# Joining two of the three pieces of probability times value in a hand-scheduled language-model block

## The chip, the cores and the metric

The kernel runs on one core of one Trainium2 chip. The metric is the device time of one execution in microseconds (us). The core's engines are named as in the profile: PE (TensorE matmul), PEld (TensorE weight loads, which overlap PE), DVE (VectorE), ACT (ScalarE), POOL (GpSimd) and SP (SyncE, which here only issues DMAs). Each engine runs its own stream of instructions in order; the streams meet only at semaphores.

## The reference

`x` is 32 rows of 512 token ids. The block computes, in float32, with C = 256 channels, 16 heads of 16, and an FFN of 1024:

```python
h = take(weight, x)                                  # 50257 x 256 table
h = h + attn(layernorm(h))
h = h + ffn(layernorm(h))

attn: q, k, v = split(x @ W_attn.T)                  # 16 heads of 16
      scores = q @ k.T / 4 + slope[head] * (key - query), -inf where key > query
      y = softmax(scores) @ v;  return y @ W_proj.T
ffn:  relu(x @ tern(W1).T + b1) @ tern(W2).T + b2
      tern(W) = clip(round(W / (mean(|W|) + 1e-5)), -1, 1)
```

## The kernel before

The 32 rows are 32 batches of 512 tokens. Everything of one batch lies in on-chip memory; float32 operands of the matmuls are split in a high and a low part (three parts for q and k), so that one product is several matmuls.

**Software pipeline.** `schedule` (L290 to L293) calls each engine's `iteration(t, par)` for t = 0 to 33, and each iteration walks 40 slots. In iteration t an engine works on four batches at a time: attention of batch t, normalisation, q, k and v of batch t+1, projection and FFN of batch t−1, gathering for batch t+2. The tables at L117 to L140 say in which slot an engine issues which stage: `QK_SLOT` a projection of q and k, `PV_SLOT` probability times value, `X2T_SLOT` the transposes ahead of the FFN, `F1_SLOT` and `F2_SLOT` the eight blocks of FFN-in and FFN-out, `SPREAD_SLOT` the copies of q and k into their scoring layout, `GATHER_SLOT` the gathers, `LN1_STAT_SLOT` and `LN1_SLOT` the first layer norm, `B2_SLOT` the addition of the second bias, `INV_SLOT`, `INV_OUT_SLOT` and `NORM_SLOT` the softmax denominators, `RESIDUAL_SLOT` a load. A slot fixes only the order within an engine's stream; when an instruction runs, semaphores decide.

**Attention.** A batch has 4 groups of 4 heads, a group 10 slots. In slot n PE computes unit n of the transposed scores (`st_unit`, L905, into one of two PSUM banks `st_bank`), ACT exponentiates it into `prob` (`exp_unit`, L567), POOL zeroes what lies in the future (`zero_future`, L452). `prob` has 10 buffers, one for each unit of a group. Row maxima come from a second, untransposed copy of the scores that runs 17 slots ahead (`s_unit`, L927; DVE's `max_unit`, L673); PE transposes them (`max_transpose`, L1039), POOL splits them, ACT casts them (L555), and SP copies them into a row of `q_aug` (`max_out`, L323), so that the transposed scores come out with the maximum subtracted. The first `st_unit` of each group waits for that copy.

**Probability times value.** For each group PE multiplies the probabilities by v (`pv`, L945, 32 columns of weights for each of the four heads side by side) in three pieces: piece 0 is key block 0 (512 queries), piece 1 key blocks 1 and 3 (384 and 128), piece 2 key block 2 (256). Each piece waits for POOL's zeroing of its units and adds one to `pv_mm`. Before the change piece 0 of a group stands in its slot 6, pieces 1 and 2 in slots 0 and 2 of the group after it. `exp_unit` of the next group waits, at its first unit, for piece 0, at its fifth for piece 1, at its ninth for piece 2, as they read the buffers of `prob` that it overwrites:

```python
part = 1 if m < 4 else 2 if m < 8 else 3
if m in (0, 4, 8):
    if g:
        act.wait_ge(pv_mm, upto(b, 12, 3 * (g - 1) + part))
```

**q and k.** Each of four projections (L962) fills a PSUM bank; ACT casts the high part (`split_high`, L549), DVE subtracts it (L711), ACT casts the middle part (`qk_middle`, L571), POOL subtracts again for the low part (`qk_low`, L458), and SP issues six copies (`spread`, L317).

**FFN.** An FFN-in block is eight matmuls into the one bank `ffn_bank` (`ffn_in`, L1013), which waits for both relus of the block before (`f1_relu`, L1008 and L649); then ACT casts the high part (L653), POOL makes the low part (L465), and FFN-out uses both (`ffn_out`, L1033).

## Time and profile before

| | before |
|---|---|
| median of 3 runs | 2094.06 us (2091.97 to 2098.28) |
| profiled execution | 2094.42 us |
| its span | 2092.7 us |
| granted TensorE clock | 0.982 of full speed |
| instructions | 49451 |
| DMA | 195.77 MB, mean 94 GB/s |
| chain of work that ended last | PE 63%, POOL 13%, SP's queue 8%, issue 6%, DMA 5% |

The span is the time from the first to the last instruction of the core in the profiled execution. The steady iterations take about 62 us each, and every one does the same, so a stage's price is read in one of them (here iteration 15, which begins at 997 us) and counted 31 or 32 times. In a timeline row several equal instructions in sequence are one row with a count (x3), from the first start to the last end, and an idle stretch of the engine just before it stands in brackets with what ended it. Matmuls are pipelined, so a row's end lies beyond the start of the next: what a stage costs is read from start to start.

### The profile page before, as it was taken

To read this page: it belongs to the slowest core of one execution; us is meant where nothing else is said; L and a number is where in the kernel's file an instruction comes from. 1 tells how busy PE (TensorE), PEld (TensorE's weight loads), DVE (VectorE), ACT (ScalarE), POOL (GpSimd) and SP (SyncE) were. 2 spreads that over 40 slices of the span, in tenths; PEclk is the share of its full clock that TensorE was granted. 3 is DMA by queue.
4 is the path that set the end of the run, shared out by engine and by line. 5 is a ranking of instruction groups with operands and counts; after the bars stand their busy time and mean duration, and the time that the engine had idled before them with its cause. 6 is when DMAs were issued, how large, how long until landed. Compare 5 with 4: busy or idle time off the path is not lost.

```text
span 2092.7 us, 49451 instructions
## 1 busy us (share of the span) xinstructions
PE 1996.1 (95%) x16562; PEld 1415.8 (68%) x16562; DVE 1525.3 (73%) x5339; ACT 1384.2 (66%) x2762; POOL 1414.5 (68%) x2701
## 2 busy tenths in 40 slices
PE   4789999999999999999999999999999999999996
PEld 3447776667777767767777767677777676777765
DVE  4777777787777777777787777777777778777641
ACT  1457776667677667777666767666777766677762
POOL 3347776676777667777667777667677766777663
PEclk8899999999999999999999999999999999999997
DMA  6332333332333333333333333333323333323310
GB/s 142 75 92 84 96 101 111 91 93 83 92 101 114 104 93 88 87 86 114 106 96 94 89 86 101 111 91 94 94 83 99 113 107 91 94 82 98 92 43 29
DMA packets 190162, 195.77 MB, mean 94 GB/s; under 512 B 44058, under 2 KB 165018, under 8 KB 189850
## 3 DMA queue, kind: packets, MB, share of 16 engines
q1 hardware_dynamic: 182180, 173.45, 29.5%
q0 software_dynamic: 6144, 16.79, 2.7%
q10 hardware_dynamic: 1584, 2.36, 0.6%
q8 instruction: 133, 2.18, 0.4%
q14 instruction: 121, 0.99, 0.2%
HBM read 37.85 MB, written 17.83 MB: 27 GB/s over the span
## 4 chain that ended last, share of the span: by engine, by line
PE 63%; POOL 13%; SPq 8%; issue 6%; DMA 5%; DVE 3%; ACT 1%; POOLq 0%; ACTq 0%; DVEq 0%
PE pv_bank L945 12%; PE st_bank L905 10%; PE acc_bank L1033 9%; PE s_bank L927 9%; PE ffn_bank L1013 7%; SPq L317 7%; PE front_bank L962 5%; PE front_bank L972 4%; POOL h_lo L465 4%; POOL prob L452 3%; POOL parts L458 3%; POOL res L472 2%; DMA q_aug<-m_parts 2%; PE front_bank L953 2%; PE acc_bank L986 1%
## 5 line engine op out<-in xcount | busy, mean ns | idle before, releaser
L673 DVE CUSTOM_DVE_ANT_0 s_bank<-s_bank,mask 128x512 f32<-128x512 f32 (+3 forms) x2048 | 960.8, 511 | 232.4 <-PE s_bank L927 228.3
L567 ACT ACTIVATE prob<-st_bank 128x512 f32<-128x512 f32 x1280 | 734.4, 598 | 231.1 <-PE st_bank L905 224.5
L452 POOL TENSOR_SCALAR_AFFINE_SELECT prob<-prob 128x256 f32<-128x256 f32 (+1 forms) x1280 | 458.3, 368 | 349.0 <-ACT prob L567 342.0
L905 PE MATMUL st_bank<-q_aug,k_aug 112*128 112x128 bf16 (+3 forms) x3584 | 509.0, 247 | 18.6 <-DMA q_aug<-m_parts 18.2
L927 PE MATMUL s_bank<-k_aug,q_aug 102*128 102x512 bf16 (+3 forms) x2048 | 494.1, 302 | 16.4 <-DVE row_max L673 9.2
L905 PEld LDWEIGHTS st_bank<-q_aug,k_aug 112*128 112x128 bf16 (+1 forms) x3584 | 233.1, 98 | 219.4 <-ACT prob L567 99.6
L465 POOL TENSOR_TENSOR h_lo<-h_full,h_hi 128x512 fp32r<-128x512 f32 x256 | 328.1, 1282 | 78.0 <-ACT h_hi L653 77.9
L945 PE MATMUL pv_bank<-prob,v_aug 128*32 128x512 f32 (+3 forms) x4096 | 357.7, 444 | 5.1 <-POOL prob L452 5.1
L1013 PE MATMUL ffn_bank<-x2T_hi,w1T 128*128 128x256 f32 x1024 | 291.6, 317 | 2.4 <-ACT h_full L649 2.0
L673 DVE DVE_READ_ACCUMULATOR2_ANT row_max<- 128x1 f32 x2048 | 284.0, 139 | 0.7
L649 ACT ACTIVATE h_full<-ffn_bank,b_col 128x256 f32<-128x256 f32 x512 | 215.4, 474 | 94.0 <-PE ffn_bank L1013 78.8
L1013 PE MATMUL ffn_bank<-x2T_lo,w1T 128*128 128x256 f32 x1024 | 256.4, 283 | 0.0
L927 PEld LDWEIGHTS s_bank<-k_aug,q_aug 102*128 102x128 bf16 x2048 | 184.4, 99 | 72.8 <-DVE row_max L673 26.7
L1033 PE MATMUL acc_bank<-w2T,h_hi 128*128 128x256 f32 x1024 | 225.8, 302 | 1.0 <-POOL h_lo L465 1.0
L1013 PEld LDWEIGHTS ffn_bank<-x2T_hi,w1T 128*128 128x128 f32 x1024 | 195.2, 191 | 38.5 <-issue 29.4
L1033 PE MATMUL acc_bank<-w2T,h_lo 128*128 128x256 f32 x1024 | 205.0, 282 | 0.0
L1013 PEld LDWEIGHTS ffn_bank<-x2T_lo,w1T 128*128 128x128 f32 x1024 | 196.1, 192 | 3.4
L945 PEld LDWEIGHTS pv_bank<-prob,v_aug 128*32 128x32 f32 x4096 | 94.1, 109 | 145.7 <-issue 110.7
L711 DVE TENSOR_TENSOR qk_rest<-front_bank,parts 128x512 f32<-128x512 f32 x125 | 86.0, 688 | 124.6 <-ACT parts L549 124.5
L458 POOL TENSOR_TENSOR parts<-qk_rest,parts 128x512 bf16<-128x512 f32 x128 | 148.9, 1163 | 38.8 <-ACT parts L571 37.2
L1033 PEld LDWEIGHTS acc_bank<-w2T,h_hi 128*128 128x128 f32 x1024 | 159.2, 190 | 12.8 <-POOL h_lo L465 1.3
L653 ACT CAST h_hi<-h_full 128x512 fp32r<-128x512 f32 x256 | 158.8, 620 | 8.1
(145 smaller groups left out, 2853.0 us busy)
## 6 DMA issues: line engine op xcount, KB each, us to landing
q_aug<-parts SPq DMA_DIRECT2D x384, 128.0 KB, 2.4
k_aug<-parts SPq DMA_DIRECT2D x384, 128.0 KB, 2.8
res<-emb SPq DMA_DIRECT2D x32, 512.0 KB, 5.0
yT<-y_raw SPq DMA_DIRECT2D x128, 128.0 KB
inv_denom<-inv_scratch SPq DMA_DIRECT2D x64, 256.0 KB
out<-res SPq DMA_DIRECT2D x32, 512.0 KB, 2.9
emb<-table,ids POOLq DMA_INDIRECT x128, 2.9
q_aug<-m_parts SPq DMA_DIRECT2D x128, 12.0 KB
```

The costliest lines, as they stand in the source:

```text
L452: pool.affine_select(out=v, in_=v, compare_op=ALU.is_ge, fill=0.0, base=0, pattern=pat, channel_multiplier=-1).then_inc(zero_done, 1)
L458: pool.tensor_tensor(parts[:, n, 2, :], qk_rest[:], parts[:, n, 1, :], ALU.subtract).then_inc(qk_lo, 1)
L465: pool.tensor_tensor(h_lo[:, 2 * u:2 * u + 2, :], h_full[:, n % 2], h_hi[:, 2 * u:2 * u + 2, :], ALU.subtract).then_inc(f1_lo, 1)
L567: act.activation(prob[:, m, :], st_bank[n % 2][:], ACT.Exp).then_inc(exp_done, 1)
L649: act.activation(h_full[:, n % 2, i, :], ffn_bank[:, 256 * i:256 * i + 256], ACT.Relu, bias=b1_col[:, 2 * u + i:2 * u + i + 1]).then_inc(f ...
L653: act.copy(h_hi[:, 2 * u:2 * u + 2, :], h_full[:, n % 2]).then_inc(f1_hi, 1)
L673: ins = dve.tensor_tensor_reduce(bank_cols, bank_cols, mask[:, T - w:T], 1.0, MASKED, ALU.add, ALU.max, row_max[:, g % 2, GH * h + qb:GH * ...
L905: ins = pe.matmul(st_bank[n % 2][:, col + a - q0:col + z - q0], k_aug[0:rows, par, GH * g + h, q0:q0 + P], q_aug[0:rows, par, GH * g + h, ...
L927: ins = pe.matmul(s_bank[n % 2][:, col:col + w], q_aug[0:K_SCORES, bp, GH * g + h, qb * P:qb * P + P], k_aug[0:K_SCORES, bp, GH * g + h, 0 ...
L945: ins = pe.matmul(pv_bank[32 * h:32 * h + 32, q0:T], v_aug[:, par, kb, GH * g + h, :], prob[:, unit, col:col + T - q0], start=(kb == 0), s ...
L1013: ins = pe.matmul(ffn_bank[:, 256 * i:256 * i + 256], w1T[:, c, P * f:P * f + P], xx[:, c, 256 * half:256 * half + 256], start=(k == 0), s ...
L1033: ins = pe.matmul(acc_bank[:, C * j:C * j + C], hh[:, f, P * j:P * j + P], w2T[:, f, :], start=first, stop=last, skip_group_check=True)
```

## The change

Piece 0 of a group moves from the group's slot 6 to slot 0 of the next group, just ahead of piece 1. The loop now walks the pieces of a slot, and slots 0 to 4 of a group belong to the group before. Eleven other tables get other slots. No instruction is added or removed on any engine.

```diff
-QK_SLOT = {9: 0, 11: 1, 18: 2, 22: 3}
+QK_SLOT = {9: 0, 11: 1, 17: 2, 23: 3}
...
-PV_SLOT = {6: 0, 0: 1, 2: 2}
+PV_SLOT = {0: (0, 1), 2: (2,)}
...
-X2T_SLOT = {18: 0, 20: 1}
-F1_SLOT = {21: 0, 23: 1, 25: 2, 26: 3, 28: 4, 33: 5, 34: 6, 37: 7}
-F2_SLOT = {3: 7, 24: 0, 26: 1, 29: 2, 33: 3, 35: 4, 38: 5, 39: 6}
+X2T_SLOT = {19: 0, 22: 1}
+F1_SLOT = {21: 0, 23: 1, 24: 2, 26: 3, 28: 4, 33: 5, 34: 6, 38: 7}
+F2_SLOT = {3: 7, 24: 0, 26: 1, 28: 2, 33: 3, 35: 4, 36: 5, 39: 6}
...
-INV_SLOT = {5: 1, 24: 0}
-INV_OUT_SLOT = {5: 1, 29: 0}
-NORM_SLOT = {11: 1, 34: 0}
-SPREAD_SLOT = {11: 0, 12: 1, 22: 2, 26: 3}
+INV_SLOT = {6: 1, 25: 0}
+INV_OUT_SLOT = {7: 1, 28: 0}
+NORM_SLOT = {12: 1, 35: 0}
+SPREAD_SLOT = {11: 0, 12: 1, 19: 2, 25: 3}
...
-B2_SLOT = {24: 0, 30: 1}
+B2_SLOT = {26: 0, 29: 1}
...
-RESIDUAL_SLOT = 9
-GATHER_SLOT = {16: 0, 17: 1, 23: 2, 24: 3}
-LN1_STAT_SLOT = {31: 0, 32: 1}
-LN1_SLOT = {35: (0, 1), 37: (2, 3)}
+RESIDUAL_SLOT = 11
+GATHER_SLOT = {16: 0, 19: 1, 23: 2, 24: 3}
+LN1_STAT_SLOT = {26: 0, 31: 1}
+LN1_SLOT = {35: (0, 1), 39: (2, 3)}
...
                     if slot % 10 in PV_SLOT:
-                        part = PV_SLOT[slot % 10]
-                        g = slot // 10 - (part > 0)
+                        g = slot // 10 - (slot % 10 < 5)
                         b, bp = (t, par) if g >= 0 else (t - 1, 1 - par)
                         if present(b):
-                            pv(b, bp, g % 4, part)
+                            for part in PV_SLOT[slot % 10]:
+                                pv(b, bp, g % 4, part)
```

PE, slots 6 and 10 of an iteration (rows with − stand only in the order before, rows with + only in the one now; a name is the tile written, then the tiles read, then rows x columns):

```order
 L905 MATMUL st_bank<-q_aug,k_aug 128x128
 L927 MATMUL s_bank<-k_aug,q_aug 128x512
-L945 MATMUL pv_bank<-prob,v_aug 32x512 x4
 L905 MATMUL st_bank<-q_aug,k_aug 128x128
 L905 MATMUL st_bank<-q_aug,k_aug 128x256
...
 L927 MATMUL s_bank<-k_aug,q_aug 128x384
 L927 MATMUL s_bank<-k_aug,q_aug 128x128
+L945 MATMUL pv_bank<-prob,v_aug 32x512 x4
 L945 MATMUL pv_bank<-prob,v_aug 32x384 x4
 L945 MATMUL pv_bank<-prob,v_aug 32x128 x4
```

Piece 0 has left its place between a score and the next transposed score, and stands at the head of piece 1's block.

PE, slots 23 to 25, with the semaphores waited for. Before, from the end of the FFN-in block of slot 23 to the start of that of slot 25:

```order
L1013 MATMUL ffn_bank<-x2T_lo,w1T 128x256
L905 MATMUL st_bank<-q_aug,k_aug 128x128 [waits exp_done]
L905 MATMUL st_bank<-q_aug,k_aug 128x256
L905 MATMUL st_bank<-q_aug,k_aug 128x128
L927 MATMUL s_bank<-k_aug,q_aug 128x512 [waits s_max]
L1039 MATMUL front_bank<-ident,m_cols 48x128 [waits m_step,qk_r]
L1033 MATMUL acc_bank<-w2T,h_hi 128x256 [waits x2t_lo,f1_lo]
L1033 MATMUL acc_bank<-w2T,h_hi 128x256
L1033 MATMUL acc_bank<-w2T,h_lo 128x256 x2
L1033 MATMUL acc_bank<-w2T,h_hi 128x256 x2
L1033 MATMUL acc_bank<-w2T,h_lo 128x256 x2
...
L1013 MATMUL ffn_bank<-x2T_hi,w1T 128x256 [waits f1_relu,x2t_lo]
```

Now:

```order
L1013 MATMUL ffn_bank<-x2T_lo,w1T 128x256
L905 MATMUL st_bank<-q_aug,k_aug 128x128 [waits exp_done]
L905 MATMUL st_bank<-q_aug,k_aug 128x256
L905 MATMUL st_bank<-q_aug,k_aug 128x128
L927 MATMUL s_bank<-k_aug,q_aug 128x512 [waits s_max]
L1039 MATMUL front_bank<-ident,m_cols 48x128 [waits m_step,qk_r]
L1013 MATMUL ffn_bank<-x2T_hi,w1T 128x256 [waits f1_relu,x2t_lo]
...
L1033 MATMUL acc_bank<-w2T,h_hi 128x256 [waits x2t_lo,f1_lo]
```

The third FFN-in block, which waits for the relus of the one before, has come from slot 25 to the place ahead of slot 24's FFN-out.

ACT, slots 8 to 11, the same rows before and now; what `pv_mm` stands for in them has moved on PE:

```order
L567 ACTIVATE prob<-st_bank 128x512 [waits pv_mm,st_mm]
L567 ACTIVATE prob<-st_bank 128x512 [waits st_mm]
L549 CAST parts<-front_bank 128x512 [waits qk_mm,aug_in0]
L567 ACTIVATE prob<-st_bank 128x512 [waits pv_mm,st_mm]
L571 CAST parts<-qk_rest 128x512 [waits qk_r]
L567 ACTIVATE prob<-st_bank 128x512 [waits st_mm]
```

The second exp that waits for `pv_mm` is slot 10's: it needs piece 0 of the group before, and the cast of qk's middle part is queued behind it.

## Rows read from the trace of the kernel before

**Rows 1.** The page's busy time by engine: us, share of the span, instructions.

```profile
PE 1996.1 (95%) x16562; PEld 1415.8 (68%) x16562; DVE 1525.3 (73%) x5339; ACT 1384.2 (66%) x2762; POOL 1414.5 (68%) x2701
```

**Rows 2.** Waits of PE: us in total, times, longest us.

```profile
PE st_bank L905 <- DMA q_aug<-m_parts: 18.2, 17, 1.7
...
PE pv_bank L945 <- POOL prob L452: 5.1, 31, 0.3
```

**Rows 3.** Timeline of PE, batch 15, slots 6 to 10: start, us, instruction.

```profile
1005.56 0.38 PE L927 MATMUL s_bank<-k_aug,q_aug 102*128 102x512 bf16 x1
1005.87 1.06 PE L945 MATMUL pv_bank<-prob,v_aug 128*32 128x512 f32 x8
1006.87 0.40 PE L905 MATMUL st_bank<-q_aug,k_aug 112*128 112x128 bf16 x3
...
1009.07 0.38 PE L927 MATMUL s_bank<-k_aug,q_aug 102*128 102x384 bf16 x2
1009.29 0.39 PE L905 MATMUL st_bank<-q_aug,k_aug 112*128 112x128 bf16 x4
...
1010.95 0.39 PE L962 MATMUL front_bank<-xT_hi,wqk_lo 128*128 128x512 f32 x1
1011.18 0.39 PE L905 MATMUL st_bank<-q_aug,k_aug 112*128 112x128 bf16 x2
...
1011.72 1.07 PE L945 MATMUL pv_bank<-prob,v_aug 128*32 128x384 f32 x16
1012.73 0.39 PE L905 MATMUL st_bank<-q_aug,k_aug 112*128 112x128 bf16 x2
```

**Rows 4.** Timeline of PE's weight loads inside slot 10's block.

```profile
1012.07 0.13 PEld L945 LDWEIGHTS pv_bank<-prob,v_aug 128*32 128x32 f32 x4 [0.19 <-issue]
1012.39 0.13 PEld L945 LDWEIGHTS pv_bank<-prob,v_aug 128*32 128x32 f32 x4 [0.19 <-issue]
```

**Rows 5.** Timeline of PE, slots 19 to 24.

```profile
1025.52 0.38 PE L927 MATMUL s_bank<-k_aug,q_aug 102*128 102x384 bf16 x2
1025.94 0.40 PE L905 MATMUL st_bank<-q_aug,k_aug 112*128 112x128 bf16 x2
...
1029.38 0.40 PE L905 MATMUL st_bank<-q_aug,k_aug 112*128 112x128 bf16 x2
...
1030.50 0.50 PE L962 MATMUL front_bank<-xT_hi,wqk_hi 128*128 128x512 f32 x1
...
1031.99 0.40 PE L905 MATMUL st_bank<-q_aug,k_aug 112*128 112x128 bf16 x2
...
1033.41 0.40 PE L905 MATMUL st_bank<-q_aug,k_aug 112*128 112x128 bf16 x3
...
1034.12 0.50 PE L1033 MATMUL acc_bank<-w2T,h_hi 128*128 128x256 f32 x2
```

**Rows 6.** Timeline of ACT, slots 10 and 11.

```profile
1011.43 0.58 ACT L549 CAST parts<-front_bank 128x512 bf16<-128x512 f32 x1 [0.82 <-PE front_bank L962]
1011.91 0.60 ACT L567 ACTIVATE prob<-st_bank 128x512 f32<-128x512 f32 x1
1012.77 0.62 ACT L571 CAST parts<-qk_rest 128x512 bf16<-128x512 f32 x1 [0.26 <-DVE qk_rest L711]
```

**Rows 7.** Timeline of POOL, slot 11.

```profile
1013.47 1.17 POOL L458 TENSOR_TENSOR parts<-qk_rest,parts 128x512 bf16<-128x512 f32 x1 [0.60 <-ACT parts L571]
```

**Rows 8.** Timeline of SP, from slot 11 on: DMA issues.

```profile
1014.66 3.85 SPq L317 DMA_DIRECT2D q_aug<-parts  x6
...
1023.83 0.77 SPq L323 DMA_DIRECT2D q_aug<-m_parts  x1
```

**Rows 9.** Timeline of ACT, slot 21: relus of an FFN-in block.

```profile
1029.58 0.84 ACT L649 ACTIVATE h_full<-ffn_bank,b_col 128x256 f32<-128x256 f32 x2 [0.25 <-PE ffn_bank L1013]
```

**Rows 10.** Timeline of POOL, slot 24: the last gather's issue.

```profile
1038.27 0.97 POOL L438 DMA_INDIRECT emb<-table,ids  x1 [0.17 <-issue]
```

**Rows 11.** The page's DMA issues: count, KB each, us to landing.

```profile
emb<-table,ids POOLq DMA_INDIRECT x128, 2.9
```

## The prediction

> **What bounds the kernel.** I read the busy time first, then what TensorE (PE) waits for, then the instructions around each stage that moves. PE is busy 1996.1 of 2092.7 us; the next engine, DVE, 1525.3 [rows 1]. So PE's stream is the bound, and a change can act in two ways: it shortens what PE executes, or it moves a wait that PE meets. In the view of waits the largest repeated one is the transposed score (L905) that waits for the row maxima `m_parts` in `q_aug`: 18.2 us in 17 places, 1.7 at the longest; the pieces of P·V (L945) wait for POOL's zeroing 31 times, 5.1 us in all [rows 2]. The sum below goes against the profiled execution's own 2094.42 us (span 2092.7), which stands 0.4 us over the median of the three runs, 2094.06. About 0.3%, 6.3 us, is what a measurement of this kernel can tell from no change.
>
> **Term 1, the joined block.** In slot 6 the score starts at 1005.56, piece 0 at 1005.87, and the next transposed score at 1006.87: 1.31 us from score to transposed score. Without a piece between them the step is 0.22 (1009.07 to 1009.29), so piece 0 alone costs 1.31 − 0.22 = 1.09 [rows 3]. In slot 10 the block of piece 1 shows what a pass costs inside a block: 384 columns take 0.35 for the first pass of the four heads (1011.72 to 1012.07), 0.32 for the second (1012.07 to 1012.39) [rows 3, 4]. Piece 0's 512 columns at that pace are 2 × 0.32 × 512/384 = 0.85, with the first pass's 0.03 on top 0.88. Joined, one of two entries and one of two exits go: 1.09 − 0.88 = 0.21 saved. The change joins four such pairs in each of 32 batches: 128 × 0.21 = **−27 us**. Ends: 0, if what I read as an edge is the piece's own time, and 128 × (1.09 − 0.85) = −31.
>
> Beside it stands a rule of the Trainium skill that speaks against this saving, "TensorE: Matmul & The Clock Gate", section "Part 2: What happens when you issue a matmul": the queue pulls weight loads ahead of running matmuls where their row groups don't conflict or they go to the background weight buffer. By it the edge of a block would already be hidden and joining would save nothing, which ends at rival C's 2114 us; by the row it costs 0.21, which ends at the sum below, and I follow the row.
>
> **Term 2, the other PE stages.** No PE instruction is added or dropped; what a block costs changes with its neighbour. The last projection of q and k stood behind piece 2 and took 1.49 (1030.50 to 1031.99) [rows 5]; its six matmuls are 0.23 apart (1010.95 to 1011.18) [rows 3], 1.38 where nothing has to be entered, and in slot 23 it stands behind a plain score: −0.11 a batch. The fourth FFN-in block loses piece 0 ahead of it; I give it and the rest of the moves −0.09. Together −0.2 × 31 = **−6 us**, ends 0 and −12.
>
> **Term 3, the new wait on ACT, and through it on SP.** The change moves piece 0 behind the score of slot 10, and ACT's exp of that slot overwrites the probabilities that piece 0 of the group before reads (L562 to L566). Before, that piece was done four slots earlier, and the exp started at 1011.91, 0.73 after the slot's first matmul (1011.18) [rows 3, 6]. Now the block starts 0.54 after that matmul (1011.72) and piece 0 ends 1.06 later; PE's last qk matmul ended at 1011.34 (1010.95 and 0.39) and released ACT at 1011.43, 0.09 later [rows 3, 6]. So the exp starts at 0.54 + 1.06 + 0.09 = 1.69. Queued behind it on ACT is the cast of qk's middle part (L571). It started at 1012.77, 1.59 after the slot's first matmul; an ACT instruction of this size lets the next one start 0.48 later (1011.43 to 1011.91) [rows 6], so now it starts at 1.69 + 0.48 = 2.17, **0.58 later**.
>
> Who waits for it: POOL subtracts the low part at once (1013.47, 1.17) [rows 7]; SP then issues twelve copies from 1014.66 on, one every 0.65, two of y, and at last the row maxima at 1023.83 [rows 8]; these land for the first matmul of slot 20 at 1025.94 [rows 5]. Nothing in that chain is idle, since SP issues back to back from 1014.66 to 1023.83, so 0.58 at its head is 0.58 at its end. PE is held there: from score to transposed score it took 0.42 (1025.52 to 1025.94), not 0.22 [rows 3, 5], in a batch too mild to be among the 17. I therefore count the delay in all 31 steady batches: 31 × 0.58 = **+18 us**; the lower end, only the 17 listed, is +10. And as slot 20 starts by this chain, PE's gain between slots 10 and 19 (one joined block less what term 2 loses there, 0.17) is spent waiting: 31 × 0.17 = **+5 us** to take back from terms 1 and 2.
>
> **Term 4, FFN-in in slot 24.** One PSUM bank serves all FFN-in blocks, so each waits for the two relus of the one before. Block 2 moves from slot 25 to 24, and between it and block 1 only a transposed score, a score and the transposed maxima are left. Counted from that transposed score, PE arrives after 0.71 (1033.41 to 1034.12, where FFN-out now starts) [rows 5]. The relus behind a block ran until 1029.58 + 0.84 = 1030.42 [rows 9], 1.04 after the transposed score at 1029.38 [rows 5]. PE waits 0.33, and some hundredths for the hand-over (0.09 above is the upper end): 0.36 × 31 = **+11 us**, ends 0, if ACT gets to the relus sooner, and +13.
>
> **Term 5, zeroing.** Piece 1's wait for POOL, 5.1 us [rows 2], gets 0.88 us of cover from piece 0 ahead of it. It would go, but POOL has gather, `b2` and low-part work at other slots there: **−3 us**, ends −5 and +3.
>
> **Costed at nothing.** Normalising y (slot 12) still precedes the projection in slot 13; the cover is POOL's work of one slot, and if that is gone, PE waits some 0.2 in a batch (+6). `SPREAD` 2 and 3 come earlier, behind an SP queue that is idle then; their readers are in the next batch. Reciprocals, their copies and the residual's load move by one or two slots ahead of readers several slots away; a miss would show as a new line in PE's waits. The maxima of group 1 now go out ahead of the reciprocal: earlier, if anything.
>
> **Sum**: 2094.4 − 27 − 6 + 18 + 5 + 11 − 3 = 2092.4, so **2092 us**: PE executes some 33 us less, and waits for nearly all of it.
>
> **Rival A, faster.** The hold at slot 20 does not grow. Its 18.2 us are uneven, 17 times up to 1.7 [rows 2], so a part comes from SP issues that sometimes run long, not from the chain's head; if those fall elsewhere in the new stream, up to 18 go: 2092 − 18 = 2074. The same comes out if ACT's cast is not late. If the relus are also in time, 2063. For it: term 1 rests on rows of PE alone. Against: the chain from ACT to slot 20 has no slack in the rows.
>
> **Rival B, slower.** DVE's statistics of the next batch go from slot 31 to 26 and need all four gathers landed, the last issued by POOL in slot 24 (1038.27, 0.97 long) [rows 10], landing a median 2.9 us from issue [rows 11]. Held DVE is held for the maxima of slots 27 and on, behind the statistics in its queue, and PE's scores wait for those two units later. By my reckoning the last landing and DVE's need meet within some tenths. If in half the batches the gather is late by one more gather issue ahead of it (0.97), 0.5 × 31 = +15: 2107. It decides once the landing is over some 3.5 us after issue. For it: the waits of scores on `row_max` would be the second place where PE is held, and POOL is loaded in those slots. Against: the median of 2.9.
>
> **Rival C, slower.** The edge of a block is hidden already: the loads of its first pass run under the matmuls ahead of it, or piece 1, which keeps its own wait, is entered anew inside the block, and the 0.21 is piece 0's own either way. Then term 1 and the 5 us taken back go: 2092 + 27 − 5 = 2114. Against it: between the two blocks of piece 1 the loads follow at 0.32 with no gap like the 0.31 at an entry (1005.56 to 1005.87) [rows 3, 4]. The first of its two forms is what the rule named under term 1 would make of this change.
>
> That the change doesn't join the pieces can be set aside: the order on PE shows the rows together in every group.
>
> **Chances.** Forecast, terms cancel to within 6.3 us: 0.40. Rival A: 0.33. Rival B: 0.18. Rival C: 0.09. The range reaches to A's 2074 and past B's 2107, with the loose ends of terms 4 and 5 on it, to 2112; outside are the double gain of A and C. The forecast's own range is 2086 to 2099. Faster 0.33, same 0.40, slower 0.27.
>
> **What would show it.** In the changed profile: slot 10 from first matmul to the next transposed score 0.88 longer than before's 1.55 (1011.18 to 1012.73) [rows 3], so 2.43, and no block of piece 0 in slot 6; ACT's exp and cast there 1.69 and 2.17 after the slot's first matmul; the wait for `m_parts` up from 18.2 towards 40; a new wait of FFN-in on ACT's relu of about 11 us; L945's wait on POOL smaller. It is wrong if slot 20 comes no later against slot 10, if `row_max` waits grow by over 10 us, or if slot 10 grows by 1.09.

## The result, and the profile after

The changed kernel takes 2151.41 us in the median of 4 runs (2148.8 to 2154.59), the kernel before, in as many runs, 2093.68 (2091.97 to 2098.28): the ratio is 1.0273, 95% interval 1.025 to 1.0295. It is slower by 57 us. The forecast was 2092, the range ended at 2112.

The profiled execution of the changed kernel has a span of 2147.0 us at a granted clock of 0.979. Its page's busy times, to be held against [rows 1]:

```profile
PE 1995.0 (93%) x16562; PEld 1427.3 (66%) x16562; DVE 1574.9 (73%) x5339; ACT 1391.5 (65%) x2762; POOL 1408.2 (66%) x2701
```

PE is busy as long as before (1996.1 us), where the sum had some 33 us less, so the 54 us of span went into waiting. DVE's busy time is up by 50 us, though it has not one instruction more. The view of PE's waits, to be held against [rows 2]:

```profile
PE st_bank L905 <- DMA q_aug<-m_parts: 31.5, 31, 2.3
PE ffn_bank L1013 <- DVE x2T_lo L800: 22.0, 24, 1.5
PE s_bank L927 <- DVE row_max L673: 15.2, 32, 1.9
PE s_bank L927 <- DMA k_aug<-k_const: 11.3, 1, 11.3
...
PE ffn_bank L1013 <- ACT h_full L649: 9.2, 31, 1.0
...
PE pv_bank L945 <- POOL prob L452: 0.2, 1, 0.2
```

Two lines were foreseen: the wait for `m_parts` rose from 18.2 to 31.5 us, and FFN-in waits 31 times for ACT's relus. Two were not: FFN-in waits 22.0 us for the low part of the transposed FFN input (`x2T_lo`, from DVE's L800), which had no line of this kind before; and scores wait 15.2 us for `row_max`, 9.2 before. One wait of 11.3 us for the constants (5.3 before) falls in the first iteration. The zeroing is no longer waited for (5.1 before).

The timeline of PE around slot 10 of iteration 15, which answers to the last rows of [rows 3]:

```profile
1041.11 0.40 PE L905 MATMUL st_bank<-q_aug,k_aug 112*128 112x128 bf16 x2
...
1041.66 1.93 PE L945 MATMUL pv_bank<-prob,v_aug 128*32 128x512 f32 x24
1043.52 0.40 PE L905 MATMUL st_bank<-q_aug,k_aug 112*128 112x128 bf16 x2
```

The joined block is there: 24 matmuls of one run, and 2.41 us from the slot's first matmul to the next slot's, where I had said 2.43. On ACT, to be held against [rows 6]:

```profile
1042.85 0.60 ACT L567 ACTIVATE prob<-st_bank 128x512 f32<-128x512 f32 x1 [0.90 <-PE pv_bank L945]
1043.34 0.61 ACT L571 CAST parts<-qk_rest 128x512 bf16<-128x512 f32 x1
```

The exp starts 1.74 us after the slot's first matmul and the cast 2.23 (1.69 and 2.17 predicted, 0.73 and 1.59 before). That part of the mechanism went as worked out. What was missed stands in slots 18 to 21. DVE there:

```profile
1056.52 2.29 DVE L694 TENSOR_SCALAR xn<-res,mean_var,rstd 128x256 f32<-128x256 f32 x2
1058.73 0.55 DVE L673 CUSTOM_DVE_ANT_0 s_bank<-s_bank,mask 128x384 f32<-128x384 f32 x1
...
1060.22 0.68 DVE L800 TENSOR_TENSOR x2T_lo<-ffn_bank,x2T_hi 128x512 fp32r<-128x512 f32 x1
```

POOL in the same stretch:

```profile
1056.08 0.77 POOL L452 TENSOR_SCALAR_AFFINE_SELECT prob<-prob 128x256 f32<-128x256 f32 x2
1056.81 1.16 POOL L458 TENSOR_TENSOR parts<-qk_rest,parts 128x512 bf16<-128x512 f32 x1
1057.93 0.40 POOL L452 TENSOR_SCALAR_AFFINE_SELECT prob<-prob 128x256 f32<-128x256 f32 x1
1058.49 0.97 POOL L438 DMA_INDIRECT emb<-table,ids  x1 [0.16 <-issue]
```

PE in the same stretch:

```profile
1056.50 0.39 PE L905 MATMUL st_bank<-q_aug,k_aug 112*128 112x128 bf16 x2 [0.50 <-DMA q_aug<-m_parts]
...
1058.91 0.39 PE L905 MATMUL st_bank<-q_aug,k_aug 112*128 112x128 bf16 x2
1059.65 0.39 PE L927 MATMUL s_bank<-k_aug,q_aug 102*128 102x256 bf16 x2 [0.35 <-DVE row_max L673]
1060.96 0.38 PE L1013 MATMUL ffn_bank<-x2T_hi,w1T 128*128 128x256 f32 x1 [0.91 <-DVE x2T_lo L800]
```

Two normalisations of `res` (L694), 0.41 us each when nothing disturbs them, take 2.29 us. The first started at 1056.52, inside POOL's row of two zeroings from 1056.08, and ended only after POOL's subtraction for the third projection (L458, 1056.81) and the zeroing behind it (1057.93). In iteration 15 of the kernel before, the normalisations were over when that subtraction began:

```profile
1025.12 0.82 DVE L694 TENSOR_SCALAR xn<-res,mean_var,rstd 128x256 f32<-128x256 f32 x2
```

```profile
1027.64 1.15 POOL L458 TENSOR_TENSOR parts<-qk_rest,parts 128x512 bf16<-128x512 f32 x1
```

After the change, DVE then has the row maxima of two score units to do, and the low part of the first transpose, whose matmuls now stand in slot 19, comes at 1060.22. FFN-in in slot 21 waits 0.91 for it. In the groups of DVE's lines the 128 normalisations of `res` take 49.7 us before and 93.6 after (busy us, mean ns), which is most of DVE's extra busy time:

```profile
L694 DVE TENSOR_SCALAR xn<-res,mean_var,rstd 128x256 f32<-128x256 f32 x128 | 49.7, 429 | 0.6 <-POOL rstd L487 0.6
```

```profile
L694 DVE TENSOR_SCALAR xn<-res,mean_var,rstd 128x256 f32<-128x256 f32 x128 | 93.6, 772 | 0.6 <-POOL rstd L487 0.6
```

The hold shows as a longer instruction: the idle time before it is the same 0.6 us.

Where the 57 us are can be read from PE's starts. The table gives the mean, over iterations 1 to 29, of the time from the first transposed score of each tenth slot to that of the next; and the first iteration, from its own first score to the next one's. (All are worked out from the starts of L905 in each trace; a ratio is to executions of the kernel before that were taken beside that kernel.)

| kernel | slots 0-9 | 10-19 | 20-29 | 30-39 | first iteration | median us | ratio to before, 95% |
|---|---|---|---|---|---|---|---|
| before | 14.23 | 15.31 | 17.66 | 14.85 | 64.2 | 2093.7 | |
| changed | 14.31 | 15.92 | 19.04 | 14.39 | 71.6 | 2151.4 | 1.025 to 1.0295 |
| e1, join alone | 14.23 | 16.00 | 18.30 | 14.51 | 64.2 | 2131.7 | 1.0152 to 1.0196 |
| e2, other slots alone | 14.45 | 15.29 | 20.47 | 14.64 | 73.1 | 2190.4 | 1.0427 to 1.0475 |
| e3, projection back in 18 | 14.25 | 16.03 | 17.59 | 14.37 | 73.2 | 2112.1 | 1.0052 to 1.0098 |
| e4, transposes back | 14.30 | 15.96 | 18.02 | 14.46 | 70.2 | 2129.9 | 1.0134 to 1.0205 |
| e5, normalisation earlier | 14.24 | 15.90 | 18.75 | 14.36 | 73.0 | 2147.3 | 1.0226 to 1.0266 |
| e8, subtraction later | 14.24 | 15.92 | 17.90 | 14.41 | 74.3 | 2119.8 | 1.0083 to 1.0143 |
| e6 = e3, cast first | 14.31 | 16.04 | 17.59 | 14.39 | 73.9 | 2113.7 | 1.0064 to 1.0101 |
| e7 = e3, copies back in 22 | 14.25 | 16.00 | 17.60 | 14.38 | 65.8 | 2106.0 | 1.0036 to 1.0067 |
| e9 = e7, chain first | 14.24 | 15.65 | 17.65 | 14.37 | 69.6 | 2096.8 | 0.9996 to 1.0019 |
| e10 = e8, copies back, chain first | 14.24 | 15.37 | 17.99 | 14.39 | 69.1 | 2099.7 | 1.001 to 1.0041 |
| e12 = e10, transposes back | 14.25 | 15.59 | 17.70 | 14.44 | 69.6 | 2102.5 | 1.0017 to 1.0045 |
| e11 = e7, FFN-in back in 25 | 14.32 | 16.02 | 18.13 | 14.35 | 69.9 | 2125.7 | 1.0131 to 1.0171 |
| e13 = e7, second group apart | 14.31 | 15.95 | 17.38 | 14.36 | 67.8 | 2098.3 | 1.0017 to 1.0039 |
| e14 = e7, two groups apart | 15.09 | 15.31 | 17.35 | 14.36 | 66.5 | 2104.6 | 1.0042 to 1.0069 |
| e15 = e14, transposes back | 15.02 | 15.34 | 16.73 | 14.41 | 70.6 | 2091.3 | 0.997 to 0.9989 |
| e16, two joined in before | 15.13 | 15.33 | 17.57 | 14.51 | 64.5 | 2117.1 | 1.0083 to 1.0127 |
| e17 = e16, projection 3 in 23 | 15.13 | 15.42 | 17.34 | 14.51 | 65.9 | 2108.9 | 1.0048 to 1.0088 |

For the changed kernel: +0.08, +0.61, +1.38 and −0.46, together 1.61 us in each of 31 iterations, some 50 us; the first iteration adds 7.4. What I had for slots 20 to 29 was near zero.

### The profile page after: what moved, and what is told of

The parts are those of the page before. It is cut to its first block, busy times and chain, and to the rows that moved or that the text cites. A ratio compares the mean times of both kernels' runs of the same rounds, so it can differ in the third digit from the quotient of the medians.

```text
span 2147.0 us, 49451 instructions
## 1 busy us (share of the span) xinstructions
PE 1995.0 (93%) x16562; PEld 1427.3 (66%) x16562; DVE 1574.9 (73%) x5339; ACT 1391.5 (65%) x2762; POOL 1408.2 (66%) x2701
## 4 chain that ended last, share of the span: by engine, by line
PE 70%; DVE 14%; issue 5%; DMA 4%; SPq 3%; POOL 2%; ACT 1%; POOLq 0%; ACTq 0%; DVEq 0%
PE pv_bank L945 12%; PE st_bank L905 11%; PE ffn_bank L1013 11%; PE acc_bank L1033 11%; PE s_bank L927 10%; PE front_bank L962 6%; DVE s_bank L673 5%; PE front_bank L972 4%; SPq L317 3%; PE acc_bank L986 2%; DVE xn L694 2%; DVE stats L680 2%; PE front_bank L953 2%; DVE res L777 2%; DMA emb<-table,ids 1%
## 5 line engine op out<-in xcount | busy, mean ns | idle before, releaser
L567 ACT ACTIVATE prob<-st_bank 128x512 f32<-128x512 f32 x1280 | 744.6, 598 | 292.4 <-PE pv_bank L945 147.4
L452 POOL TENSOR_SCALAR_AFFINE_SELECT prob<-prob 128x256 f32<-128x256 f32 (+1 forms) x1280 | 451.3, 364 | 360.9 <-ACT prob L567 352.8
L905 PE MATMUL st_bank<-q_aug,k_aug 112*128 112x128 bf16 (+3 forms) x3584 | 508.5, 246 | 32.4 <-DMA q_aug<-m_parts 31.5
L927 PE MATMUL s_bank<-k_aug,q_aug 102*128 102x512 bf16 (+3 forms) x2048 | 495.5, 303 | 29.4 <-DVE row_max L673 15.2
L465 POOL TENSOR_TENSOR h_lo<-h_full,h_hi 128x512 fp32r<-128x512 f32 x256 | 328.4, 1283 | 149.4 <-ACT h_hi L653 148.9
L905 PEld LDWEIGHTS st_bank<-q_aug,k_aug 112*128 112x128 bf16 (+1 forms) x3584 | 237.7, 98 | 177.0 <-ACT prob L567 43.3
L945 PE MATMUL pv_bank<-prob,v_aug 128*32 128x512 f32 (+3 forms) x4096 | 341.6, 453 | 0.2 <-POOL prob L452 0.2
L1013 PE MATMUL ffn_bank<-x2T_hi,w1T 128*128 128x256 f32 x1024 | 284.5, 311 | 31.6 <-DVE x2T_lo L800 22.0
L927 PEld LDWEIGHTS s_bank<-k_aug,q_aug 102*128 102x128 bf16 x2048 | 179.5, 99 | 98.5 <-DVE row_max L673 46.8
L945 PEld LDWEIGHTS pv_bank<-prob,v_aug 128*32 128x32 f32 x4096 | 107.2, 111 | 192.8 <-issue 162.8
L458 POOL TENSOR_TENSOR parts<-qk_rest,parts 128x512 bf16<-128x512 f32 x128 | 149.1, 1165 | 31.5 <-ACT parts L571 30.8
L1033 PEld LDWEIGHTS acc_bank<-w2T,h_lo 128*128 128x128 f32 x1024 | 158.7, 190 | 0.0
```

The lines of the kernel that those rows point to most:

```text
L452: pool.affine_select(out=v, in_=v, compare_op=ALU.is_ge, fill=0.0, base=0, pattern=pat, channel_multiplier=-1).then_inc(zero_done, 1)
L458: pool.tensor_tensor(parts[:, n, 2, :], qk_rest[:], parts[:, n, 1, :], ALU.subtract).then_inc(qk_lo, 1)
L465: pool.tensor_tensor(h_lo[:, 2 * u:2 * u + 2, :], h_full[:, n % 2], h_hi[:, 2 * u:2 * u + 2, :], ALU.subtract).then_inc(f1_lo, 1)
L567: act.activation(prob[:, m, :], st_bank[n % 2][:], ACT.Exp).then_inc(exp_done, 1)
L905: ins = pe.matmul(st_bank[n % 2][:, col + a - q0:col + z - q0], k_aug[0:rows, par, GH * g + h, q0:q0 + P], q_aug[0:rows, par, GH * g + h, ...
L927: ins = pe.matmul(s_bank[n % 2][:, col:col + w], q_aug[0:K_SCORES, bp, GH * g + h, qb * P:qb * P + P], k_aug[0:K_SCORES, bp, GH * g + h, 0 ...
```

## The experiments

My theory after the result (theory 1): the moved stages made DVE late for slot 21, the join itself nearly pays for its own cost. The rival (theory 2): the join, by the held exp, delays everything up to slot 21. The first four runs tell them apart.

**e1, the join alone.** The kernel before with only this, and the loop that walks the pieces of a slot:

```diff
-PV_SLOT = {6: 0, 0: 1, 2: 2}
+PV_SLOT = {0: (0, 1), 2: (2,)}
```

> The kernel before with the joined block alone, all other slots as before. Theory 1 (the late stage is FFN-in's first block in slot 21, which waits for the low part of x2T from DVE, and the slots moved for other stages made it late): the join costs about what it saves, 128 x 0.22 saved against some 20 us through ACT and SP to slot 20, so 2085 to 2100 us; the wait of L1013 on x2T_lo stays absent and no normalisation of res (L694) takes over 1 us. Theory 2 (the join itself holds ACT and through it everything up to slot 21): 2130 us or more.

2131.66 us, and neither theory holds. The wait on `x2T_lo` is absent, as theory 1 has it, but the join costs 37 us. That is theory 2's time, but not by its path, as slot 21 has no such wait and the one for `m_parts` is 16.3 us (18.2 before). PE's waits in e1:

```profile
PE s_bank L927 <- DVE row_max L673: 38.4, 51, 1.4
PE ffn_bank L1013 <- ACT h_full L649: 19.6, 33, 1.0
```

Two waits that no theory had: in slots 17 and 18 the scores wait for row maxima (slot 17 is 0.23 us longer, slot 18 0.86), and in slot 26 FFN-in waits for the relus of the block before, which stands in slot 25. In the order before, piece 0 stood in slots 16 and 26: its 1.09 us gave DVE and ACT the time that they need there. This is a third effect, lost cover.

**e2, the other slots alone.** The changed kernel with the pieces apart:

```diff
-PV_SLOT = {0: (0, 1), 2: (2,)}
+PV_SLOT = {6: (0,), 0: (1,), 2: (2,)}
```

> The changed kernel with the three pieces back in slots 6, 0 and 2, all other slots as changed. Theory 1: the loss stays, 2135 to 2160 us, with L1013 waiting for x2T_lo some 20 us or more and one of four normalisations of res at 1.9 us. Theory 2: near before, 2090 to 2105 us.

2190.43 us, beyond theory 1's range: the other slots alone (thirteen tables, not eleven) cost 96 us, and `x2T_lo` is waited for 28.8 us. Slots 10 to 19 are as before (15.29), so the 0.61 there belongs to the join. The parts don't add: the join costs 37 us on the old slots and gains 39 on the new ones. Two of the moved stages stand where piece 0 gave time before: the third projection ahead of slot 18 (e3) and the third FFN-in block (e11). That this makes up the whole difference was not shown.

**e3 and e4, one stage back.**

```diff
-QK_SLOT = {9: 0, 11: 1, 17: 2, 23: 3}
+QK_SLOT = {9: 0, 11: 1, 18: 2, 23: 3}
```

> The changed kernel with the third projection of q and k back from slot 17 to 18. Theory 1 in its first form (POOL's subtraction for that projection, one slot early, holds DVE's normalisation of res, 1.95 us in place of 0.41, and DVE hands x2T_lo on late): that normalisation falls back to 0.4 us, the wait of L1013 on x2T_lo falls from 22 us to under 6, and the time to 2105 to 2130 us. Second form (the transposes ahead of the FFN one slot late are enough alone): over 2140 us with the wait still there. Theory 2: no change, 2145 to 2155.

```diff
-X2T_SLOT = {19: 0, 22: 1}
+X2T_SLOT = {18: 0, 20: 1}
```

> The changed kernel with the two transposes ahead of the FFN back from slots 19 and 22 to 18 and 20. Theory 1, second form (the transpose is late, and DVE's low part of it stands behind the row maxima of slot 20): the wait of L1013 on x2T_lo goes, 2100 to 2125 us, though the normalisation of res still takes 1.9 us. First form: part of the wait stays, since DVE is as late as before, 2125 to 2145. Theory 2: no change, 2145 to 2155.

e3: 2112.06 us; the normalisations of `res` take 49.8 us, the wait on `x2T_lo` is 1.5 us, and slots 20 to 29 are as short as before. The first form of theory 1 stands. But the score of slot 18 waits for row maxima again, as in e1 (37.4 us against 15.2). e4: 2129.91 us; the normalisation is still stretched, and now the transpose itself, in slot 18, waits for it (L1000 on `xn`, 21.4 us in 32 places). The late thing is the normalisation; which slot the transposes have decides only who waits for it.

**e5 and e8, the meeting itself.** e3 moved a projection on PE too. These two leave it in slot 17. e5 does DVE's normalisation a slot earlier, e8 issues POOL's subtraction for that projection a slot later in POOL's order:

```diff
-STAT2_LAG, NORM2_LAG = 1, 4
+STAT2_LAG, NORM2_LAG = 1, 3
```

> The changed kernel with DVE's normalisation of res one slot earlier (slots 16 and 17, not 17 and 18), so that it no longer runs beside POOL's subtraction for the third projection, which stays where the change put it. Theory (that meeting stretches the normalisation to 1.95 us and makes x2T_lo late): the third of four normalisations back to about 0.4 us, the wait of L1013 on x2T_lo from 22 us to under 6, 2105 to 2125 us. Rival (the projection in slot 17 itself delays what follows): the wait stays, 2140 us or more.

```diff
-if slot - 1 in QK_SLOT and present(t + 1):
+if slot - 1 in QK_SLOT and QK_SLOT[slot - 1] != 2 and present(t + 1):
     qk_low(t + 1, QK_SLOT[slot - 1])
+if slot - 2 == slot_of(QK_SLOT, 2) and present(t + 1):
+    qk_low(t + 1, 2)
```

> The changed kernel with POOL's subtraction for the third projection one slot later in POOL's order, all else as changed. Theory of the meeting with DVE's normalisation: the normalisation is over when the subtraction starts, x2T_lo in time, 2105 to 2125 us. If the subtraction then meets another of DVE's normalisations or delays POOL's zeroing, the loss only moves: 2135 us or more, with a wait that the trace names. Rival (the projection's slot itself): wait on x2T_lo unchanged near 22 us.

e8: 2119.84 us, 31.6 less than the changed kernel, by one instruction's place on POOL. The row of the 128 normalisations in DVE's groups (busy us, mean ns), and PE's wait that went from 22.0 to this (lines are shifted by 2 in this kernel):

```profile
L696 DVE TENSOR_SCALAR xn<-res,mean_var,rstd 128x256 f32<-128x256 f32 x128 | 50.0, 431 | 0.6 <-POOL rstd L487 0.6
```

```profile
PE ffn_bank L1015 <- DVE x2T_lo L802: 1.5, 1, 1.5
```

The expectation's first range holds. The meeting is shown as the cause of slot 21's wait, and so of more than half of the 57 us. e5 misses its number: 2147.34 us. The normalisation is short again and the wait on `x2T_lo` is 1.5 us, but one slot earlier it stands ahead of row maxima that are needed at once, and the wait for these rises from 15.2 to 33.3 us. DVE has no room there.

**e6, e7 and e9, the chain to slot 20 and the first iteration.** All three start from e3.

```diff
+if slot - 1 == slot_of(QK_SLOT, 0) and present(t + 1):
+    qk_middle(t + 1, 0)
 if present(t):
     exp_unit(t, slot)
...
-if slot - 1 in QK_SLOT and present(b):
+if slot - 1 in QK_SLOT and QK_SLOT[slot - 1] > 0 and present(b):
     qk_middle(b, QK_SLOT[slot - 1])
```

> The kernel with the third projection back in slot 18, and ACT's cast of the first projection's middle part issued ahead of slot 10's exp, not behind it. Theory (exp waits for piece 0 and holds the cast, 0.6 us, and all of SP's chain to slot 20): the cast starts 1.6 us after slot 10's first matmul, not 2.23, slots 10 to 19 together are shorter by 0.4 to 0.7 us in each of 31 batches, 2112 - 12 to 22, so 2090 to 2100 us. Rival (the wait for row maxima in slot 18 sets when slot 20 starts): 2108 to 2114 us.

```diff
-SPREAD_SLOT = {11: 0, 12: 1, 19: 2, 25: 3}
+SPREAD_SLOT = {11: 0, 12: 1, 22: 2, 25: 3}
```

> The kernel with the third projection back in slot 18, and SP's third group of copies back from slot 19 to 22, behind the constants of slot 21. Theory (in the first iteration the constants now stand behind a group that waits for its data): the one wait for k_const falls from 10.4 to about 5 us, the first iteration from 73 to about 65, the rest stays: 2102 to 2107 us. Rival (the first iteration is longer for another reason): 2109 to 2114 us.

e9 is e7 with the cast first, as in e6, and the same on POOL:

```diff
+if slot - 1 == slot_of(QK_SLOT, 0) and present(t + 1):
+    qk_low(t + 1, 0)
 if present(t):
     zero_future(t, slot)
...
-if slot - 1 in QK_SLOT and present(t + 1):
+if slot - 1 in QK_SLOT and QK_SLOT[slot - 1] > 0 and present(t + 1):
     qk_low(t + 1, QK_SLOT[slot - 1])
```

> The kernel with the third projection back in slot 18 and the third group of copies back in slot 22 (2106 us), and the chain to slot 20 ahead of the held exp on both engines: ACT's cast ahead of slot 10's exp, and POOL's subtraction ahead of the zeroing of that exp's result. With the cast alone moved, POOL still started 3.04 us after slot 10's first matmul, as the zeroing stood ahead of it. Theory (held exp, then ACT's and POOL's order, then SP): the subtraction starts at 2.3 us, as before the change, the row maxima leave 0.6 us earlier, slots 10 to 19 are 0.4 to 0.6 us shorter: 2088 to 2096 us. Rival (the wait for row maxima in slot 18 sets slot 20): 2102 to 2108.

e6, 2113.67 us, is a miss, at its rival's time but for another reason: the cast starts at 1.59 again, but POOL's subtraction at 3.04, no earlier than the 2.92 of e3, because the zeroing of the held exp's result is ahead of it. e9 moves it ahead of that: the subtraction starts at 2.29 and SP's first copy at 3.48, as before the change (2.29 and 3.49); PE's wait for `m_parts` (lines are shifted by 4 in this kernel) is

```profile
PE st_bank L909 <- DMA q_aug<-m_parts: 5.9, 6, 1.8
```

against 14.9 in e7, slots 10 to 19 are 0.35 us shorter and the whole 9 us (e9's first iteration is 3.8 longer than e7's). So the held exp is what made slot 20 late, through ACT and through POOL. It gives back some 11 us (31 × 0.35) of the 18 that I had priced, and the time is just past the expected 2096, as PE still waits for row maxima in slot 18 (36.4 us in all). Where that wait is small, in e10 against e8, the same edits take 0.55 us off slots 10 to 19, 17 us of the 18. e7: 2105.97 us, 6 less than e3, and the first iteration is 7.4 shorter: in iteration 0 the changed order put SP's constants behind a group of copies that waited for its data.

**e10 and e12, the losses undone together.**

> The changed kernel with its own slots for PE, and four orders mended on the other engines: POOL's subtraction for the third projection a slot later (2120 us alone), the third group of copies back in slot 22 (worth 6 in the first iteration), and the chain to slot 20 ahead of the held exp on ACT and on POOL. If the three losses add: 2120 - 6 - 19 = 2095, between 2088 and 2100. If PE's joined block then shows its saving in full in slots 10 to 19, where nothing else is seen to wait: 2075 to 2088, faster than before. If the moves get in each other's way: 2105 or more.

> As the kernel with the four orders mended, and the transposes ahead of the FFN back in slots 18 and 20. Slot 20 then again holds a transpose behind the joined block, and slot 18 a transpose that gives DVE time. If x2T_lo was still late in slot 21: 5 to 15 us less than the kernel with the four orders mended. If not: the same within 5 us, or up to 10 us more where the first transpose waits for the normalisation of res in slot 18.

e10 is the changed kernel, its third projection left in slot 17, with the edits of e8, e7 and e9; e12 also has e4's. They take 2099.7 and 2102.47 us: e10 has the changed kernel's order on PE, unaltered, and 52 of the 57 us are gone by four moves on ACT, POOL and SP: the losses add, as the first of the expectation's three cases has it. e12's transposes give nothing, as the first waits for the normalisation (L1006 in this kernel, 21.3 us), the end that its expectation named.

**e11, FFN-in.**

```diff
-F1_SLOT = {21: 0, 23: 1, 24: 2, 26: 3, 28: 4, 33: 5, 34: 6, 38: 7}
+F1_SLOT = {21: 0, 23: 1, 25: 2, 26: 3, 28: 4, 33: 5, 34: 6, 38: 7}
```

> The kernel with the third projection back in slot 18 and the third group of copies back in slot 22 (2106 us), and the third FFN-in block back from slot 24 to 25. By the prediction's fourth term the wait of L1013 on ACT's relu in slot 24, 9 us, goes: 2097 us. By the theory of lost cover (piece 0 in slot 26 stood between the third block and the fourth, and with it gone the fourth waits for relu in slot 26 as it did with the join alone, some 0.7 us): the wait doubles to about 20 us, 2112 to 2120.

2125.71 us, 20 more than e7 and past the expected 2120 (the first iteration is 4.1 longer than e7's), and FFN-in's wait on relus is 18.7 us where e7 has 9.0. The prediction's fourth term had the size of the new wait right, but not what it replaced: with piece 0 gone from slot 26, the block in slot 25 would have cost more.

**e13, e14, e15: piece 0 given back as cover.** From e7, with a table by slot and the loop to match; e13 has piece 0 of the second group alone in slot 16, e14 also that of the first in slot 6, and e15 is e14 with e4's transposes. The table shown is e14's:

```diff
-PV_SLOT = {0: (0, 1), 2: (2,)}
+PV_SLOT = {0: (0, 1), 2: (2,), 6: (0,), 10: (1,), 12: (2,), 16: (0,), 20: (1,), 22: (2,), 30: (0, 1), 32: (2,)}
```

> The kernel with the third projection back in slot 18 and the third group of copies back in slot 22 (2106 us), with piece 0 of the second group alone back in slot 16, the other three groups joined. Theory of lost cover (piece 0's 1.09 us in slot 16 gave DVE time for the second layer norm, and with it gone the score of slot 18 waits 0.87 us for row maxima): slot 18 goes from 2.97 to 2.10 us, the wait for row_max from 37 us to 10 or less; slots 10 to 19 stay near 16.0, as SP's chain sets them, and slot 20 loses the 0.86 of piece 0: 2106 - 25, so 2075 to 2090 us, less if slot 21 then waits for x2T_lo. Rival (the wait in slot 18 comes from the projection's or the transposes' new slots): the wait stays near 37 us, 2095 to 2110.

> As the one before, with piece 0 of the first group also back in slot 6, so that only the last two groups are joined. Theory (the held exp of slot 10 is then gone too): the cast starts 1.6 us after slot 10's first matmul, slots 10 to 19 together come to 15.3 to 15.5 us, the 0.15 to 0.17 us lost in slots 6 and 9 come back, two joins of 0.22 us a batch remain: 2060 to 2085 us, faster than before. Rival (the other moved slots carry the loss): 2090 us or more.

> As the one before, with the transposes ahead of the FFN back in slots 18 and 20. If with slot 20 shorter FFN-in of slot 21 waits for x2T_lo in the kernel before this one: 10 to 25 us faster than that. If it does not: the same within 6 us.

PE's waits in e13:

```profile
PE ffn_bank L1013 <- DVE x2T_lo L800: 17.0, 25, 1.5
...
PE s_bank L927 <- DVE row_max L673: 9.7, 17, 2.0
```

The wait for row maxima goes from 37.2 us to 9.7 and slot 18 from 2.97 to 2.12 us: lost cover is shown. But 17.0 us come back one wait further on, at slot 21, as slot 20 is now shorter than DVE needs, and the time falls by 8 us, not 25 (the expectation's "less if"). e14 is a miss at 2104.56: the chain is at its old times (cast at 1.60) and slots 10 to 19 at 15.31, but slots 0 to 9 take piece 0 back and grow by 0.78, more than the 0.64 that slots 10 to 19 gain against e13. e15 removes the wait of slot 21 by the transposes' old slots: 2091.26 us, ratio 0.997 to 0.9989. It is the one kernel here below the kernel before, by 0.2%, which is less than the 0.3% that the prediction took as the least that can be told from no change. In the one profiled execution of each, its iterations 1 to 29 take 1783.7 us, 15.9 less than before (1799.6), but the stretch ahead of the first score is 2.4 longer, the first iteration 6.4, and what follows iteration 29 5.7. So this order gains 0.55 us in each steady iteration and loses nearly all of it at the two ends; what makes the ends longer was not tried.

**e16 and e17, can a join pay by itself?** e16 is the kernel before with e14's table and the changed slots of FFN-in and FFN-out; e17 also has the fourth projection in slot 23.

> The kernel before, with pieces 0 and 1 joined in the last two groups only (slots 30 and 0) and the changed slots of FFN-in and FFN-out; every other slot as before. Theory (a join pays 0.22 us where no engine needed piece 0's time, and the zeroing of slot 30 is no longer waited for; FFN-in in slot 24 gives back 0.3): 0.4 to 0.55 us a batch and the first iteration at 64 us as before: 2076 to 2086 us. Rival (the first iteration is longer in every kernel with FFN-in's new slots, or slots 20 to 29 wait anew): 2089 or more.

> As the one before, with the fourth projection in slot 23, as the change has it. Theory of neighbours (behind piece 2 it took 1.49 us, behind a plain score about 1.38): 0.1 us a batch less, 3 us: 2073 to 2084 us. Rival (its waits move to the row maxima of slot 24, which stood 0.11 us later in the changed kernel): the same or up to 4 us more than the one before.

Both miss: 2117.14 and 2108.9 us. FFN-in waits 32.5 us for relus in e16 (slot 24 lasts 3.80, not 3.17), and 9.3 in e17, but there FFN-out waits 13.9 us for POOL's low part (L465), 2.2 in e15, which differs from e17 in POOL's slots among others; which of them makes it was not tried. So the changed slots of the FFN need the fourth projection in its changed slot, and something more of the changed order, beside them. Neither kernel shows two joins that pay by themselves.

## Why the prediction was wrong

**Term 1 had the price of a join right.** The block costs 0.86 in place of 1.09: 0.23 saved, 0.21 predicted. Rival C, and with it the rule of the Trainium skill that stood against the saving ("TensorE: Matmul & The Clock Gate", "Part 2: What happens when you issue a matmul"), is not what the row shows: the edge is not hidden here.

**Term 3 was right in mechanism and size at its own place** (the cast 0.64 us later, 0.58 predicted; slots 10 to 19 longer by 0.61); the edits of e9 undid it, by 0.55 us in e10. It left out that POOL is held by the same exp.

**Terms 4 and 5 were right in size**: 9.2 us for 11, and 4.9 gained where I took 3. Term 4 was misjudged as a loss by the change; e11 shows it as the smaller of two.

**What failed is the end of term 2**, where the moved projection and the transposes were counted by their neighbours on PE alone ("the rest of the moves −0.09"). Each of these stages issues work on ACT, DVE, POOL and SP. The third projection's subtraction on POOL came one slot earlier and fell on DVE's normalisation, 0.41 us became 1.95, and the transposes a slot later left no slack for that. Slots 20 to 29 grew by 1.38 us in each iteration, 43 us. With the subtraction alone moved back behind the normalisation (e8) 1.14 of the 1.38 are gone, and 31.6 us of the whole. The trace of before had the warning. Its view of line L694, where a row gives the shortest, median and longest time in ns of the normalisations of one tensor:

```profile
L694 DVE TENSOR_SCALAR xn<-emb,mean_var,rstd x128: 399/661/1372, 16.8 to 1923.1; 128x256 f32<-128x256 f32 x128
L694 DVE TENSOR_SCALAR xn<-res,mean_var,rstd x128: 382/408/784, 155.0 to 2063.3; 128x256 f32<-128x256 f32 x128
```

The same 128 x 256 elements took 0.40 to 1.37 us on `emb`, a spread that an engine's own work does not explain. Thirty of them took 1.36 to 1.37 us, and each of the thirty started 0.1 us after POOL's normalisation of y (L478, some 1.3 us) and ended 0.15 us after its end. After:

```profile
L694 DVE TENSOR_SCALAR xn<-emb,mean_var,rstd x128: 403/493/1503, 16.8 to 1979.2; 128x256 f32<-128x256 f32 x128
L694 DVE TENSOR_SCALAR xn<-res,mean_var,rstd x128: 381/410/2007, 162.3 to 2118.7; 128x256 f32<-128x256 f32 x128
```

The Trainium skill has the rule, "SBUF — State Buffer", section "Who interferes with whom": a `tensor_scalar` of VectorE in a two-port mode and an instruction of GpSimd take turns for one pair of ports, whoever issues first keeps it for the whole instruction, and the other is blocked. The trace agrees that DVE is held for whole POOL instructions (1.95 us for 0.41), so the streams of DVE and POOL meet here at something else than a semaphore; no run shows which mode the normalisation was in. But the one that started first was not always served first. The normalisation of 1056.52 was passed by two POOL instructions that started after it (1056.81, 1057.93). Of the 30 normalisations of `res` that took over 1 us after the change, 27 ended 0.15 us after the zeroing behind the subtraction. The other 3, and all 30 in e2 (1.41 us at the median), ended 0.15 us after the subtraction itself, and the zeroing behind it took 0.45 to 0.47 us, not 0.40 or 0.41 as behind the 27. What decides which engine comes next, the runs do not show.

**The second failure is the cover.** Term 1 counted the 27 us as gained unless something took them back in slots 10 to 19. Piece 0 was work that PE did while ACT and DVE caught up. e13 shows it for slot 18 and e11 for slot 26. In the changed kernel itself the waits there are the smaller ones (15.2 us for row maxima in all, 9.2 for relus), but two losses of the same kind stand in it. Slot 9 lasts 2.04 us and 1.90 in e14, where piece 0 is back in slot 6 (1.89 before); and slot 6 without piece 0 lasts 0.63 us where slot 16, the same step, lasts 0.46. Together that is 0.32 us in an iteration, some 10 us in all, and more than the 0.23 that the join saves in slots 0 to 9. The trace of the changed kernel names what holds PE. In every one of iterations 1 to 29, slot 7's first matmul starts 0.06 us after ACT's exp of slot 5 ends, and slot 9's score 0.06 us after a row maximum of DVE; in the kernel before both were done at least 0.6 us ahead of PE. The view of waits lists neither, as PE's matmul before is still shown running until then, so such a hold counts as busy.

**The third is the first iteration**, 7.4 us, which I had put under "costed at nothing": "behind an SP queue that is idle then" holds for every iteration but the one in which the constants are sent.

Rival B's hold came, but not its cost. DVE's statistics did wait for the gather in slot 26, as these rows of DVE's waits show, the first from before and the second from after:

```profile
DVE stats L680 <- DMA emb<-table,ids: 13.9, 1, 13.9
```

```profile
DVE stats L680 <- DMA emb<-table,ids: 32.3, 30, 13.3
```

PE, however, has no idle time in slots 25 to 29 of iterations 1 to 29, and slots 27 to 29 together last 3.34 us, 3.39 before. The hold of DVE that cost time was the one by POOL's subtraction, in slot 18.

## What to carry to other kernels

A stage that moves on the busiest engine carries its work on all the others with it: list each of its instructions there, and look at what runs beside it now. A hold by another engine can show as a longer instruction rather than as a wait, so look for one whose duration varies in the trace before costing a move at nothing. And a block that is taken out from between two stages was time for the engines that serve them: price the edge that is saved against each wait within the next three slots, and look at the first and last rounds too, which can lose what the steady ones gain.

## What the runs showed of the hardware

The edge of a block of 32-column weights among 128-column ones costs 0.23 us here: slot 10 is 0.86 longer with piece 0 in the block, slot 16 1.09 shorter without it. Whether the width of the weights or their type makes it was not tried. A normalisation of 128 x 256 float32 on DVE, 0.41 us, took up to 2.01 us beside POOL, and neither the subtractions of DVE that read PSUM (0.66 to 0.69 us in every run) nor the row maxima (0.08 us between the shortest and the longest of one width in a run) showed anything of the kind. Four edits that leave every PE instruction in place, on ACT, POOL and SP (e10), were worth 52 us of 2151.
